# Maxima of scores 7 tiles ahead instead of 9, and first copies of q and k issued between weight stores

**Profiler page.** One profiled execution on the slowest core, in us unless ns is written; L12 is line 12 of the kernel. 1 busy time (PEld: TensorE's weight loads), 2 busy tenths in 40 slices (PEclk: granted clock), 3 DMA queues, 4 the chain that ended last, 5 costly groups with the idle time before them and its releaser, 6 DMA issues.

```text
span 2935.4 us, 33246 instructions
## 1 busy us (share of the span) xinstructions
PE 2865.1 (98%) x12160; PEld 2340.4 (80%) x12160; DVE 2115.3 (72%) x2934; ACT 1572.2 (54%) x1915; POOL 417.8 (14%) x253
## 2 busy tenths in 40 slices
PE   4999999999999999999999999999999999999997
PEld 3888888888888888888888878888888888888876
DVE  4777767777677777777767777677776777767775
ACT  2566436664366643666436664366643665446653
POOL 2011010110101201111011110111110111101111
PEclk9999999999999999999999999999999999999999
DMA  8321222222233122321123221332213322133110
GB/s 310 91 76 44 101 72 83 76 62 72 72 85 78 58 72 77 96 67 53 72 78 103 66 70 50 90 99 67 80 40 83 97 66 80 44 87 105 48 40 29
DMA packets 119009, 230.35 MB, mean 78 GB/s; under 512 B 48704, under 2 KB 48960, under 8 KB 115392
## 3 DMA queue, kind: packets, MB, share of 16 engines
q1 hardware_dynamic: 118848, 228.23, 25.9%
HBM read 131.47 MB, written 28.02 MB: 54 GB/s over the span
## 4 chain that ended last, share of the span: by engine, by line
PE 91%; DVE 3%; DMA 3%; ACT 2%; issue 1%; POOL 1%; SPq 0%; POOLq 0%; DVEq 0%; ACTq 0%
PE ps_s L1199 9%; PE ps_s L1200 9%; PE ps_misc L1193 8%; PE ps_acc L1249 8%; PE ps_acc L1250 8%; PE ps_acc L1260 8%; PE ps_misc L1141 6%; PE ps_misc L1143 6%; PE ps_misc L1142 6%; PE ps_s L1142 4%; PE ps_s L1143 4%; PE ps_s L1141 4%; PE ps_misc L1405 2%; PE ps_acc L1405 2%; PE ps_misc L1395 2%; PE ps_misc L1396 2%
## 5 line engine op out<-in xcount | busy, mean ns | idle before, releaser
L653 ACT ACTIVATE eh<-ps_s 128x1024 fp32r<-128x1024 f32 (+1 forms) x640 | 602.2, 941 | 741.6 <-PE ps_s L1200 740.6
L884 DVE TENSOR_REDUCE mx_half<-ps_misc 128x1 f32<-128x512 f32 x976 | 664.3, 685 | 351.4 <-PE ps_misc L1193 340.5
L930 DVE TENSOR_TENSOR el<-ps_s,eh 128x1024 fp32r<-128x1024 f32 (+1 forms) x640 | 710.5, 1110 | 82.1 <-ACT ps_s L656 55.8
L656 ACT ACTIVATE ps_s<-ps_s 128x1024 f32<-128x1024 f32 (+1 forms) x640 | 599.6, 937 | 0.0
L1249 PE MATMUL ps_acc<-eh,vh 128*128 128x512 f32 x1024 | 404.4, 395 | 1.6 <-ACT hf L691 1.6
L1250 PE MATMUL ps_acc<-eh,vl 128*128 128x512 f32 x1024 | 403.9, 394 | 0.0
L1199 PE MATMUL ps_s<-q_hh,k_hl 128*128 128x512 f32 x896 | 356.5, 398 | 3.4 <-DVE el L930 2.5
L1200 PE MATMUL ps_s<-q_lm,k_h 65*128 65x512 f32 x896 | 355.1, 396 | 0.0
L1260 PE MATMUL ps_acc<-el,vh 128*128 128x512 f32 x1024 | 308.8, 392 | 0.0
L1193 PE MATMUL ps_misc<-k_hl,q_hh 128*128 128x512 f32 x720 | 297.8, 423 | 5.1 <-DVE mx_half L884 5.0
L1193 PEld LDWEIGHTS ps_misc<-k_hl,q_hh 128*128 128x128 f32 x720 | 219.3, 309 | 57.3 <-DVE mx_half L884 29.9
(11 more groups left out here) (156 smaller groups left out, 4382.9 us busy)
## 6 DMA issues: line engine op xcount, KB each, us to landing
w_qk<-qk_hl SPq DMA_DIRECT2D x70, 512.0 KB, 3.4
w_v<-v_hl SPq DMA_DIRECT2D x22, 1024.0 KB, 6.6
x_in<-in_x SPq DMA_DIRECT2D x8, 2048.0 KB, 8.1
x_mid<-in_x SPq DMA_DIRECT2D x8, 2048.0 KB, 8.4
out<-x_mid SPq DMA_DIRECT2D x16, 1024.0 KB, 4.5
k_hl<-q_hh SPq DMA_DIRECT2D x96, 128.0 KB, 2.2
k_hl<-q_lm SPq DMA_DIRECT2D x96, 128.0 KB, 2.2
q_hh<-q_hh SPq DMA_DIRECT2D x96, 128.0 KB, 2.2
```

The costliest lines, as they stand in the source:

```text
L653: nc.scalar.activation(eh[i % 2][:, 0:width], src, ACT.Exp, scale=scale).then_inc(e_hi, 1)
L884: drain(nc.vector.reduce_max(mx_half[h % 2][:, t, n : n + 1], misc(pair), AX_X), what)
L930: nc.vector.tensor_tensor(el[i % 2][:, 0:width], src, eh[i % 2][:, 0:width].bitcast(F32), ALU.subtract).then_inc(emptied, 1)
```

**Starting point.**

| | before |
|---|---|
| median of 3 runs | 2938.38 us |
| profiled execution, its own time | 2937.39 us |
| span of the profiled execution | 2935.4 us |
| granted TensorE clock, mean | 0.997 |
| PE busy | 2865.1 us (98%) |
| DVE busy | 2115.3 us (72%) |
| ACT busy | 1572.2 us (54%) |
| DMA queue q1, share of 16 engines | 25.9% |
| share of PE in the chain that ended last | 91% |
| max product to misc (L1193), matmuls | x720, 297.8 us, mean 423 ns |

**Task.**

```python
# layer 0
xn = group_norm(x, norm_w, norm_b)
qkv = jnp.einsum('bchw,oc->bohw', xn, qkv_w)
q, k, v = jnp.split(qkv.reshape(Bx * NUM_HEADS, 3 * head_dim, N), 3, axis=1)
attn = jax.nn.softmax(jnp.einsum('bct,bcs->bts', q * scale, k * scale), axis=-1)
h = jnp.einsum('bts,bcs->bct', attn, v).reshape(Bx, Cx, Hx, Wx)
x = jnp.einsum('bchw,oc->bohw', h, proj_w) + proj_b[None, :, None, None] + x
# layer 1
q = jnp.einsum('dc,bcn->bnd', Wq, xf) + bq
k = jnp.einsum('dc,bcn->bdn', Wq, xf) + bq[:, None]
attention = jax.nn.softmax(jnp.einsum('bnd,bdm->bnm', q, k), axis=-1)
v = jnp.einsum('ec,bcn->ben', Wv, xf) + bv[:, None]
out = gamma[0] * jnp.einsum('bcj,bij->bci', v, attention) + x
```

**Patch.**

`MAX_AHEAD` goes from 9 to 7. The prologue makes max tiles 0 to 6 of head 0 instead of 0 to 7 and the first of head 1, and a v tile, half of one or a part of head 1 stands between any two of them; tile 5 uses the two banks of `misc`, the other six the `acc` bank. The second half's maxima of a head are now finished in step 1 of that head itself (they were finished in step 7 of the head before), and the first half's in step 5 of the head before (step 3 before); their row transfers move accordingly in the DMA program. In the first image, the copies of q and k of head 0 are issued between the stores of the weight pieces and not behind all of them.

```diff
@@ -31,13 +31,13 @@
 TILES = HEADS * ST + NH * ST
 
 
-MAX_AHEAD = 9
+MAX_AHEAD = 7
 
 
 PROLOGUE = (
     ("v", 0), ("v", 1), ("qk", 0, 0), ("qk", 0, 1), ("v", 2), ("qk", 1, 0), ("v", 3), ("max", 0, 0), ("qk", 1, 1), ("max", 0, 1),
-    ("v", 4), ("max", 0, 2), ("va", 5), ("max", 0, 3), ("vb", 5), ("max", 0, 4), ("max", 0, 5), ("va", 6), ("max", 0, 6),
-    ("max", 0, 7), ("vb", 6), ("va", 7), ("max", 1, 0), ("vb", 7),
+    ("v", 4), ("max", 0, 2), ("va", 5), ("max", 0, 3), ("vb", 5), ("max", 0, 4), ("va", 6), ("max", 0, 5), ("vb", 6),
+    ("max", 0, 6), ("v", 7),
 )
 FIRST_PROLOGUE = PROLOGUE[2:4] + PROLOGUE[0:2] + PROLOGUE[4:]
 
@@ -103,9 +103,9 @@
 
     if h == HEADS:
         return (("acc", ("max", h, t)),) if t % 2 else tuple((MISC[n], ("max", h, t, n)) for n in range(NH))
-    if h == 0 and t in (5, 7):
+    if (h, t) == (0, 5):
         return tuple((MISC[n], ("max", h, t, n)) for n in range(NH))
-    if h == 0 or (h, t) == (1, 0):
+    if h == 0 and t < MAX_AHEAD:
         return (("acc", ("max", h, t)),)
     return tuple(("m1", ("max", h, t, n)) for n in range(NH))
 
@@ -386,22 +386,6 @@
                     qk_hl[0:HEADS, :, part, :].rearrange("h p n -> p h n"),
                     wqk_parts[part].rearrange("p (h n) -> p h n", h=HEADS).bitcast(F32),
                 ).then_inc(wqk_out, 16)
-            for i in range(KT):
-                sp.wait_ge(w2_split, i + 1)
-                for part, tile in enumerate((w2_high[i].bitcast(F32), w2_raw[i])):
-                    if i < KT // 2:
-                        dst = v1_hl[:, part, i * N : (i + 1) * N]
-                    else:
-                        t = NH * (i - KT // 2)
-                        dst = p_hl[t : t + NH, :, part, :].rearrange("t p n -> p t n")
-                        tile = tile.rearrange("p (t n) -> p t n", t=NH)
-                    sp.dma_start(dst, tile).then_inc(w2_out, 16)
-            sp.wait_ge(w2_split, KT + 1)
-            for part, tile in enumerate((wq1_high.bitcast(F32), wq1_raw)):
-                sp.dma_start(qk_hl[HEADS, :, part, :], tile).then_inc(w2_out, 16)
-            sp.wait_ge(w_split, KT + 1)
-            sp.dma_start(v_hl.rearrange("p a (k n) -> p a k n", k=KT), w_v[:].bitcast(F32)).then_inc(wv_out, 16)
-
             def load_wqk(h):
                 i = h % 2
                 sp.dma_start(w_qk[i][:].bitcast(F32), qk_hl[h].rearrange("p a (k n) -> p a k n", k=KT)).then_inc(
@@ -475,16 +459,16 @@
                 ).then_inc(row_back[n], 16)
 
             def prologue(im):
-                for n in range(NH):
-                    moves(im, 0, n)
+                if im:
+                    for n in range(NH):
+                        moves(im, 0, n)
                 load_wqk(2)
                 for n in range(NH):
                     moves(im, 1, n)
                 load_wqk(3)
                 for h in range(2):
                     twin(im, h)
-                for n in range(NH):
-                    max_row(im, 0, n)
+                max_row(im, 0, 0)
 
             def spread_denominators(b, h):
                 sp.wait_ge(drained["acc"], use(b, ("pv", h), done=1))
@@ -506,22 +490,21 @@
                     if h + 2 < HEADS:
                         move_high(b, h + 2, 0)
                         move_low(b, h + 2, 0)
+                    max_row(b, h, 1)
                     if h:
                         return_inverses(b, h - 1)
                     if h + 2 < HEADS:
                         twin_q(b, h + 2, 0)
-                    if h < LAST:
-                        max_row(b, h + 1, 0)
                     if h + 2 < HEADS:
                         moves(b, h + 2, 1)
                     if h + 4 <= HEADS:
                         load_wqk(h + 4)
                     if h == 5 and next_x is not None:
                         load_wqk(1)
+                    if h < LAST:
+                        max_row(b, h + 1, 0)
                     if h + 2 < HEADS:
                         twin(b, h + 2)
-                    if h < LAST:
-                        max_row(b, h + 1, 1)
                     if h == 1:
                         sp.wait_ge(out_done, 16 + b * NH * 16)
                         sp.dma_start(x_mid[:], image_x).then_inc(mid_loaded, 16)
@@ -549,6 +532,29 @@
                     sp.wait_ge(out_ready, b * NH + n + 1)
                     sp.dma_start(image_out[:, :, half(n)], x_mid[:, :, half(n)]).then_inc(out_done, 16)
 
+            def store_piece(i):
+
+                sp.wait_ge(w2_split, i + 1)
+                for part, tile in enumerate((w2_high[i].bitcast(F32), w2_raw[i])):
+                    if i < KT // 2:
+                        dst = v1_hl[:, part, i * N : (i + 1) * N]
+                    else:
+                        t = NH * (i - KT // 2)
+                        dst = p_hl[t : t + NH, :, part, :].rearrange("t p n -> p t n")
+                        tile = tile.rearrange("p (t n) -> p t n", t=NH)
+                    sp.dma_start(dst, tile).then_inc(w2_out, 16)
+
+            store_piece(0)
+            store_piece(1)
+            moves(0, 0, 0)
+            store_piece(2)
+            moves(0, 0, 1)
+            store_piece(3)
+            sp.wait_ge(w2_split, KT + 1)
+            for part, tile in enumerate((wq1_high.bitcast(F32), wq1_raw)):
+                sp.dma_start(qk_hl[HEADS, :, part, :], tile).then_inc(w2_out, 16)
+            sp.wait_ge(w_split, KT + 1)
+            sp.dma_start(v_hl.rearrange("p a (k n) -> p a k n", k=KT), w_v[:].bitcast(F32)).then_inc(wv_out, 16)
             sp.wait_ge(wqk_out, 2 * 16)
             prologue(0)
             sp.wait_ge(w2_out, (2 * KT + 2) * 16)
@@ -898,8 +904,8 @@
                         lo_qk(im, *what[1:])
                     if what[0] == "max":
                         row_max(im, *what[1:])
-                        if what[1] == 0 and what[2] % QT == QT - 1:
-                            full_max(im, 0, what[2] // QT)
+                        if what[2] == QT - 1:
+                            full_max(im, 0, 0)
 
             dve.wait_ge(x_loaded, 16)
             for i in range(KT * NH):
@@ -966,8 +972,10 @@
                             add_proj(*PROJECT_AT[before][1:])
                         if maximum:
                             row_max(b, *maximum, only=0)
-                        if j in (3, 7) and h < LAST:
-                            full_max(b, h + 1, j // 4)
+                        if j == 1:
+                            full_max(b, h, 1)
+                        if j == 5 and h < LAST:
+                            full_max(b, h + 1, 0)
                         head_exp_lo(h, j)
                         if h and j == 1:
                             invert_denominators(h - 1)
```

**Outcome.** Change in run time: -0.32%.

The changed kernel takes 2928.26 us (median of 8 runs, 2927.52 to 2929.84) against 2938.36 us before (8 runs, 2935.26 to 2939.49), a ratio of 0.9968 with a 95% interval of 0.9957 to 0.9979. It is faster by 10.1 us, or 0.34%, where 15.4 us were forecast.

The account below looks back on a forecast made before the run. TensorE, busy for 98% of the span, was taken to bound the kernel, so only gaps count: 2938 us less 7.5 and 9, rounded a little towards no change, gives 2923 us, range 2914 to 2932.

Parts of the forecast that it names:

- The first image: First image: first head's maxima products wait for q and k copies behind weight stores; 7.5 of 7.9 us expected back.
- The prologues: Every prologue: two pairs of adjacent maxima tiles outrun VectorE's reductions; separating them wins about 1.1 us per image, 9 over eight.
- The body: Body: the maxima row, stored behind a weight load, keeps some 1 to 2 us to spare; moved tiles cost the same.
- The feared slower ending: Body: the row comes late by about 1 us before most of the 56 next heads, giving some 2970 us; slower 0.04.

**Why the prediction was partly right.**

The time came out at 2928.26 us, inside the forecast range of 2914 to 2932 us and on the forecast side, but only 10.1 of the expected 15.4 us were won. The kernel is faster for two reasons: its prologues lose less time on reductions (with the maxima and the new prologue alone it took 2931.14 us, where 2938.63 us were measured beside it for the kernel before), and in the first image TensorE no longer waits for the copies of q and k (with the new order of stores alone it took 2933.05 us). The second gain was mostly lost again to a new wait behind it. That the total stayed in the range is luck as far as the first image goes: its term failed, and the range was wide enough. Where the missing microseconds went:

**The first image: 7.5 us expected, about 2 us kept. This step failed.** It held that the copies of q and k, issued between the stores of weights, would let the first maxima run without a wait and that those microseconds would reach the end. The first half is so: 17 products that took 11.8 us take 3.9. The second is not. TensorE was due at the first scores at 73.4 us in place of 82.87, 9.5 us sooner, and there it waited 3.45 us for inputs that come from the same transfer queue, the copy of head 0's keys and the row of maxima, and then ran 14 products at half pace, which cost 2.9 us more. That is the main reason why the change brought less than forecast: with just these two transfers issued sooner, the wait and the slow stretch vanished, and the kernel took 2922.84 us (ratio to before 0.9947, against 0.9968 for the change). With the row alone issued sooner it took 2928.16 us and waited 4.42 us for the key copy, so both were late; the key copy alone was not tried.

The trace of the kernel before had the numbers for this. There the copies of head 0's and head 1's keys were issued from 69.99 us and took 5.3 us to land, at about 75.3 us, and the row was issued at 74.21 us and took 2.8, until 77.0; the first scores started at 82.87 us. That was a slack of 5.9 us behind a loss of 7.9. Bringing TensorE forward by 9.5 us had to turn the rest, some 3.6 us, into a new wait, unless those transfers came forward as well. They did not: the queue issued them at 70.58 and 71.77 us, and the row landed at 76.9 us, as before. Only the reason had changed: before, the row was issued as soon as its maxima were complete (74.2 us); after, they were complete at 66.4 us and the row stood 5.4 us in the queue program. The forecast looked for slack only in the body, the heads after the prologue.

The Trainium skill's page "DMA: Bandwidth & Descriptors", section "Queues, rings and completion order", says that each DMA engine takes the descriptors of a ring in order. The trace agrees: the 2 KB row took 5.1 us to land behind a weight load and two key copies, 1 MB in all, and 2.0 us when it was issued ahead of them.

The slow stretch follows from the wait. Over 76.9 to 83.0 us the granted clock was 0.50 of full speed, which is 1.2 GHz, after TensorE had stood still for 3.45 us; without the stand-still the same products ran at a granted clock of 1.00 beside busier transfers. The 0.70 us waits in every prologue were followed by products at the full pace of 0.23 us. The Trainium skill's page "TensorE: Matmul & The Clock Gate", section "What's actually happening", says that the clock has just two levels and lists the lower one, 1.2 GHz, for an idle array; the trace agrees, with 0.43 us between starts after the wait and 0.23 us elsewhere.

**The prologues: 9 us over eight images expected, 5.4 us measured in the seven later ones. The mechanism was right at one of its two places, so the term was too large.** The term was 1.1 us an image. The traces show that the stretch from an image's first product to its first product with v fell by 1.65 us (44.38 to 42.73), of which 0.93 us is just the four products that moved to the body: 0.7 us is net. The forecast took both places where two max tiles stood side by side as lost time that half a v tile between them gives back. The second was (tiles 6 and 7: four products took 1.65 us, and now tile 6 takes 0.47 us for two). At the first, the loss came from the tile before the pair: tile 4 writes the bank that tile 3 used half a v tile before, and VectorE finishes the reduction of tile 3 only 0.15 us before tile 4 starts, so three products took 1.09 us before and still take 1.08, and not 0.69. With the maxima and the new prologue alone the kernel took 2931.14 us, so this part stands without the other. In the first image of the changed kernel it brings nothing, as TensorE then waits for the queue anyway.

**The body: no change expected but for a risk, and little seen.** The two tiles that moved lengthened it by 0.93 us (262.45 to 263.38 us in a typical image), four products at the full pace. The row of the next head, stored behind a weight load, landed 1.4 us before its scores in the head that was read, within the estimated 1 to 2 us. The feared slower ending, a row late by about 1 us before most of the 56 next heads, came only in a small part: in four heads of the profiled execution the row landed after its scores were due, by 0.2 to 0.75 us, 1.5 us in all. In the worst of them the weight load ahead of the row took 5.5 us to land and not the usual 3.5. So the estimate holds for a usual head and not for each.

Of the 10.1 us between the medians the two profiled executions show 7.5: 2.1 us up to the second image and 5.4 us after it. The remaining 2.6 us are of the size of the spread of single runs (2935.26 to 2939.49 us before), and what they consist of is not settled.

**What to carry to other kernels.**

Before counting on a removed wait, follow the engine to its next inputs and subtract: landing time of each (in the trace of before) against the new, earlier time of need. If they come from the same queue as what was removed, they don't move with the engine, and the gain is capped by their slack; move all of them, as moving one of two late transfers (the row, without the key copy) brought the first scores no sooner. For a bank that is written again, ask when the reduction of the tile before it ends; that two tiles stand side by side does not yet make them the cause of a loss.

**What the runs showed of the hardware.**

A wait can cost nearly twice its length on TensorE: 3.45 us of standing still were followed by half pace that cost 2.9 us more. How much follows is not fixed. The changed kernel ran 14 products at about 0.43 us after 3.45 us of waiting; with the order of stores alone and 3.0 us of waiting it was 8, and with the row of maxima alone issued sooner and 4.42 us of waiting it was 7. In these two the first products after the wait still ran faster (starts at 77.15, 77.46 and 77.70 us with the order of stores alone). The same holds for the start of the kernel, which no version changed: the half pace lasted 13 or 14 products in the traces before and after, and 8 or 9 in the four experiments, and the first v product started anywhere from 39.9 to 41.3 us. Differences of 1 us between two traces of this kernel need not come from the edit.

The time that a transfer takes to land depends on what was issued ahead of it: the same 2 KB row landed 2.0 us after its issue when it was issued ahead of the weight load and the key copies, 2.8 us in the kernel before, where it was issued some 4 us after them, and 5.1 us right behind these 1 MB.

At full clock the starts of these 512-column products stood 0.227 us apart in runs of v products, and 0.22 to 0.24 us, 0.232 in the median, over the whole execution. The Trainium skill's page "TensorE: Matmul & The Clock Gate", section "Wait — 56ns, not 53.3ns?", has 215.7 ns for 512 columns at the full clock and 426.7 ns at half. The half-clock figure is met (0.43 us); at full clock the traces show 5 to 8% more than the page, and they decide here.
